# Second-layer biases of a top-2 mixture of experts: added once per token through turned weights, not laid into the PSUM bank ahead of each tile

## The chip, the cores and the metric

One Trainium2 chip, all 8 cores, one launch. Each core works on its own 4 of the 32 sequences with the same program. The metric is the device time of the slowest core in microseconds, the median of several runs.

## The reference

For each of 32 sequences of 375 tokens with 64 features: keep the 187 tokens of highest score, each times the sigmoid of its score (`h`); add an 8-head cosine attention with a relative bias (`h = h + attn(layernorm(h))`); add a mixture of experts. The last part is the one that matters here:

```
xn     = layernorm(layernorm(h)) * gamma + beta
logits = xn @ Wr + br                       # 8 experts
w_full = softmax over the top 2 logits, 0 for the other 6
y      = sum over e of w_full[e] * (gelu(xn @ W1[e] + b1[e]) @ W2[e] + b2[e])
out    = h + y
```

The tensors: `W1` 8 x 64 x 128, `W2` 8 x 128 x 64, `b2` 8 x 64, all float32. All eight experts are computed for all tokens, and the weights are applied afterwards. So the bias part of `y` is `w_full @ b2`, which is linear in the weights and doesn't depend on the hidden layer.

## The kernel before

A core's 4 sequences are 8 token tiles of 94 and 93 tokens (`m` = 0 to 7). The tokens sit on partitions in `hsel` (`h_tiles` is the same tensor by tile); it holds `h`. Every engine has its own program, in an order that is written out by hand, and waits on counting semaphores.

The expert stage overlaps the end of attention and goes in three chunks of tiles, `CHUNKS`: sequences 0 and 1 (4 tiles), sequence 2 (2 tiles), sequence 3 (2 tiles). For a chunk `c`:

- VectorE makes the normed tokens: `norm_moments`, `norm_step` (a root by Newton steps), `norm_tokens` (L898, L902) and `norm_parts` (L911, L913, which split them into two float16 parts in `xs`).
- TensorE transposes them into the PSUM bank `MA` (`transpose_normed`, L1345), and ScalarE or VectorE copies them to `xsT`. `route` (L1352) makes the logits, also in `MA`.
- VectorE makes the gate weights `wfull` in nine steps, `choose(c, 0)` to `choose(c, 8)`. The semaphore `gates[c]` counts them. The last one needs a tanh of ScalarE (`gate_weight`).
- TensorE computes the first layer in `first(b, e)` (L1361, both tiles of a sequence at once), ScalarE applies the gelu (L545) and writes `hT`. `first` may run three matmul groups ahead of the gelu.
- TensorE computes the second layer in `second(m, part)`: 4 experts per call, 64 columns of one 512-column bank for each expert. One float32 matmul shows as two records. Before part 0 of a tile, a float16 matmul of two rows of ones (`ones16`) with `b2rows` (high and low part of the biases) fills the bank with the 8 x 64 biases (L1382). The last tile is split into two banks of four experts each, with a bias matmul of 256 columns ahead of both (L1380).
- VectorE multiplies the bank by the weights (`weight`, L968, into `yw`), and GpSimd adds the eight experts' parts up in a tree of three adds (L372) and then adds `hsel` (L375, into `yo`). It does so for tiles 0 to 6 in order. Tile 7 is done by VectorE in eight multiply-adds out of PSUM (`accumulate`, L983), the first four of which need only the first bank.
- The sync queue (SP) stores the tiles in order (L306), tile 7 last.

TensorE's main loop runs over k = 0 to 15. It calls `second(k // 2, k % 2)`, then whatever else is due at that k, and then some `first` calls of later sequences: `project(3)` (the last attention output) and `transpose_normed(1)` after k = 0, `route(1)` after k = 1, `transpose_normed(2)` after k = 6, `route(2)` after k = 7.

The bias rows are made during attention: ScalarE copies `b2raw` to float16 (`high_biases`, L556), VectorE makes the two parts (`bias_rows`, L998 and L1000). They come from a 4 KB load.

Of the kernel before, what the change touches and what calls it, by code (L numbers as in the profile page):

```python
# [13 lines left out]
B_ALL, N, C = 32, 375, 64  # L14
# [73 lines left out]

def audio_tower(nc, x, small, weights, row_params, experts, w1_twice, w2_rows, b2_twice, rel_log, out):
    f32, f16, i32 = mybir.dt.float32, mybir.dt.float16, mybir.dt.int32  # L90
# [6 lines left out]
    with ctx:  # L97
# [6 lines left out]
        def sem(name):  # L104
# [75 lines left out]
        wr_raw, b1c = experts_p[:, 0:E], experts_p[:, E:2 * E]  # L180
        b2raw = sb("b2raw", [2, E * C])
        b2hi = sb("b2hi", [2, E * C], f16)
        part_sign = sb("part_sign", [2, 1])
        b2rows = sb("b2rows", [2, E * C], f16)
        ones16 = sb("ones16", [2, HALF], f16)
        wrs = sb("wrs", [128, 2, E], f16)
# [54 lines left out]
            gelu_done y_ready y_read y_sum y_out y_last out_done half_ready c_small c_weights c_rows  # L241
            m2b_scaled t1_act kT_zero low0_done sooner_done low_done b2_done b2_masked y_sums spare""".split()
        S = {n: sem(n) for n in names}
# [9 lines left out]
         c_small, c_weights, c_rows, m2b_scaled, t1_act, kT_zero, low0_done, sooner_done, low_done,  # L253
         b2_done, b2_masked, y_sums, spare) = [S[n] for n in names]
        gates = (gates0, gates1, gates2)
# [8 lines left out]
        def _(sp):  # L264
# [29 lines left out]
            sp.dma_start(w1raw[:, :, :].rearrange("p e h -> p (e h)"), w1_twice).then_inc(c_moe, 16)  # L294
            sp.dma_start(b2raw[:, :], b2_twice).then_inc(c_moe, 16)
            sp.dma_start(w2[:, :, :].rearrange("p e d -> p (e d)"), w2_rows).then_inc(c_moe2, 16)
# [15 lines left out]
        def _(pool):  # L312
# [55 lines left out]
            for m in range(POOL_TILES):  # L368
                pool.wait_ge(y_read, m + 1)
                for n, half in enumerate((4, 2, 1)):  # L370
                    passed(pool, y_sum, 3 * m + n)
                    nc.gpsimd.tensor_tensor(yw[:, m, 0:half, :], yw[:, m, 0:half, :], yw[:, m, half:2 * half, :],  # L372
                                            ALU.add).then_inc(y_sum, 1)
                pool.wait_ge(y_sum, 3 * m + 3)
                nc.gpsimd.tensor_tensor(yo[:, m // 2, m % 2, :], yw[:, m, 0, :], hsel[:, m // 2, m % 2, :],  # L375
                                        ALU.add).then_inc(y_out, 1)
# [3 lines left out]
        def _(act):  # L380
# [167 lines left out]
            def high_weights():  # L548

                act.wait_ge(c_moe, 16 * 3)  # L550
                nc.scalar.activation(w1s[:, :, 0, :], w1raw[:, :, :], ACT.Copy, scale=WSCALE)
                nc.scalar.activation(wrs[:, 0, :], wr_raw, ACT.Copy, scale=WSCALE).then_inc(experts_ready, 1)

            def high_biases():

                nc.scalar.activation(b2hi[:, :], b2raw[:, :], ACT.Copy).then_inc(b2_done, 1)  # L556

# [60 lines left out]
            exps(1, 3)  # L618
            high_biases()
            exps(1, 4)  # L620
# [37 lines left out]
            for b in range(B):  # L658
                for e in range(E):
                    gelu(b, e)  # L660
                    if b == 0 and e == E - 1:
                        gate_weight(0)
                    if b == 1 and e == 2:
                        experts_input(1)
                    if b == 2 and e == 6:
                        experts_input(2)
                    if b == 2 and e == 7:
                        gate_weight(1)
            gate_weight(2)


        @block.vector
        def _(dve):
# [12 lines left out]
            nc.vector.memset(qk_inv[:, 1, :], 1.0 / (KSCALE * KSCALE))  # L686
            nc.vector.memset(ones16[:, :], 1.0)
            nc.vector.memset(dist16[:, :, 0:1], 0.0)
# [283 lines left out]
            def accumulate(m):  # L972

                total = yo[:, m // 2, m % 2, :]
                for e in range(E):
                    if e == 0:
                        dve.wait_ge(half_ready, 1)
                    else:
                        dve.wait_ge(y_sums, e)
# [14 lines left out]

            def bias_rows():

                dve.wait_ge(b2_done, 1)
                nc.vector.tensor_scalar(b2raw[:, :], b2raw[:, :], ident[0:2, 1:2], None, ALU.mult).then_inc(b2_masked, 1)  # L998
                dve.wait_ge(b2_masked, 1)
                nc.vector.scalar_tensor_tensor(b2rows[0:2, :], b2hi[:, :], part_sign[:, :], b2raw[:, :], ALU.mult,  # L1000
                                               ALU.add).then_inc(b2_masked, 1)

# [12 lines left out]
            sum_score(0)  # L1015
            nc.vector.tensor_tensor(part_sign[:, :], ident[0:2, 0:1], ident[0:2, 1:2], ALU.subtract)
            gates_open(0, 1)
# [92 lines left out]
            split_max(2, 7)  # L1110
            bias_rows()

# [56 lines left out]
            for i in range(4, 8):  # L1169
                choose(2, i)  # L1170
            weight(1, 1)
            choose(2, 8)
            weight(2, 0)
            accumulate(2 * B - 1)


        @block.tensor
        def _(pe):
# [186 lines left out]
            def second(m, part):  # L1365
# [6 lines left out]
                if part == 0:  # L1372
# [183 lines left out]

            pe.wait_ge(c_moe2, 16)
            pe.wait_ge(experts_ready, 1)
            pe.wait_ge(low_done, 2)
            pe.wait_ge(b2_masked, 2)  # L1560
            pe.wait_ge(t1_out, 2 * B)
# [24 lines left out]
            for k in range(2 * 2 * B):  # L1586
# [60 lines left out]
```

## Time and profile before

| | us |
|---|---|
| median of 2 runs (102.73 and 102.84) | 102.79 |
| the profiled execution, its own time | 102.6 |
| its span on the slowest core (core 1) | 100.9 |
| spans of the 8 cores | 100.0 to 100.9 |
| busy: TensorE, VectorE, ScalarE, GpSimd | 90.7, 76.6, 58.1, 22.7 |
| mean granted TensorE clock | 0.990 to 1.000 |

All times in the rows are us from the start of the span. The 1.7 us between the span and the own time are outside what the engines show.

### The profile page before, as it was taken

Reading aid. Unit: us, or ns where it says so; the run is one execution under the profiler, and the core shown is the slowest. Engines: PE = TensorE matmul, PEld = TensorE weight load, DVE = VectorE, ACT = ScalarE, POOL = GpSimd, SP = SyncE. Lnnn points to the kernel's source line nnn. Section 1 sums busy time; section 2 is a strip of 40 time slices with the busy share of each in tenths; the row PEclk is TensorE's granted clock in tenths of the full one; section 3 lists DMA queues with packets and bytes.
Section 4 is the critical chain, followed back from the end, with each engine's and each line's share of the span. In section 5 each row is a group of like instructions: output and inputs, shape, how many; then the busy total and the mean of one; then the engine's idle time right before and its main releaser. Section 6 shows DMA issues by size and latency. Waiting matters only on the chain.

```text
span 100.9 us, 2534 instructions; the slowest of 8 cores (100.0 to 100.9 us)
## 1 busy us (share of the span) xinstructions
PE 90.7 (90%) x903; PEld 68.7 (68%) x903; DVE 76.6 (76%) x271; ACT 58.1 (58%) x152; POOL 22.7 (22%) x61
## 2 busy tenths in 40 slices
PE   0999999897999699999799999997988999999960
PEld 0685598697887387657585588645846988798840
DVE  5859987999899837784657656878696699997481
ACT  2984433174586756766986656357499655547000
POOL 6670020010040000031040000000000036588880
PEclk9999999999999999999999999999999999999997
DMA  1600264982000000000000000000000000000000
GB/s 48 140 30 0 59 126 112 220 229 102 6 3 0 0 0 6 0 0 3 0 0 6 0 0 0 6 0 0 0 0 6 0 3 10 7 12 19 12 9 19
DMA packets 4514, 3.02 MB, mean 30 GB/s; under 512 B 1251, under 2 KB 4243, under 8 KB 4501
## 3 DMA queue, kind: packets, MB, share of 16 engines
q1 hardware_dynamic: 4351, 2.81, 11.6%
q8 instruction: 7, 0.11, 0.4%
q10 hardware_dynamic: 150, 0.04, 0.2%
q14 instruction: 6, 0.05, 0.2%
HBM read 2.65 MB, written 0.21 MB: 28 GB/s over the span
## 4 chain that ended last, share of the span: by engine, by line
PE 65%; DVE 19%; ACT 7%; issue 4%; POOL 1%; POOLq 0%; ACTq 0%; DVEq 0%
PE s L1292 9%; PE s L1395 7%; PE s L1266 5%; PE s L1384 5%; PE MB L1312 5%; PE s L1296 4%; PE s L1268 4%; PE s L1361 2%; PE s L1412 2%; DVE yo L983 2%; PE s L1227 2%; DVE stack L851 2%; PE s L1187 2%; PE MB L1321 1%; PE MB L1384 1%
## 5 line engine op out<-in xcount | busy, mean ns | idle before, releaser
L851 DVE TENSOR_REDUCE stack<-s 94x2 f16<-94x374 f32 x32 | 16.9, 545 | 8.8 <-PE s L1268 8.5
L512 ACT ACTIVATE P<-s 94x376 f32<-94x376 f32 (+1 forms) x32 | 15.3, 480 | 12.7 <-PE s L1296 10.6
L372 POOL TENSOR_TENSOR yw<-yw 94x256 f32<-94x256 f32 (+2 forms) x21 | 10.6, 503 | 32.7 <-DVE yw L968 31.5
L1292 PE MATMUL s<-bias_k,flip 96*94 96x376 f16 (+1 forms) x64 | 15.7, 325 | 0.1
L1395 PE MATMUL s<-ident 128*128 128x128 f16 (+1 forms) x168 | 13.3, 237 | 2.3 <-POOL ident L318 2.3
L1395 PEld LDWEIGHTS s<-ident 128*128 128x128 f16 (+1 forms) x168 | 11.8, 110 | 3.3 <-POOL ident L318 2.3
L545 ACT ACTIVATE hT<-s,experts_p 128x188 f32<-128x188 f32 x32 | 11.1, 422 | 3.7 <-PE s L1361 3.6
L1266 PE MATMUL s<-bias_q,flip 96*94 96x374 f16 x32 | 10.7, 333 | 1.2 <-ACT kT L500 0.6
L1296 PE MATMUL s<-qT,kT 128*94 128x188 f16 (+1 forms) x64 | 10.4, 243 | 0.0
L1268 PE MATMUL s<-kT,qT 128*94 128x374 f16 x32 | 10.3, 323 | 0.0
L1384 PE MATMUL s<-w,hT 128*94 128x64 f32 x96 | 10.0, 249 | 0.0
L1384 PEld LDWEIGHTS s<-w,hT 128*94 128x94 f32 x96 | 8.8, 162 | 1.4 <-issue 1.1
L1296 PEld LDWEIGHTS s<-qT,kT 128*94 128x94 f16 (+1 forms) x64 | 7.8, 122 | 2.4
L1292 PEld LDWEIGHTS s<-bias_k,flip 96*94 96x94 f16 (+1 forms) x64 | 6.7, 124 | 2.6 <-issue 0.6
L351 POOL TENSOR_TENSOR stack<-qn,stack 94x128 f16<-94x128 f32 x6 | 2.4, 423 | 26.6 <-ACT stack L479 26.6
L1361 PE MATMUL s<-xsT,w1s 128*128 128x188 f16 x64 | 7.8, 245 | 0.3 <-ACT hT L545 0.3
L1312 PE MATMUL MB<-P,V 93*32 93x188 f32 (+1 forms) x128 | 8.0, 333 | 0.0
L1266 PEld LDWEIGHTS s<-bias_q,flip 96*94 96x94 f16 x32 | 3.9, 121 | 3.7 <-DVE stack L851 1.4
L1361 PEld LDWEIGHTS s<-xsT,w1s 128*128 128x128 f16 x64 | 5.1, 101 | 1.4 <-ACT hT L545 0.7
L730 DVE SCALAR_TENSOR_TENSOR flags<-s,sc,before 125x375 f16<-125x375 f32 x9 | 5.2, 605 | 0.4 <-PE s L1187 0.4
L737 DVE TENSOR_SCALAR onehot<-place,rank,gate 125x188 f32<-125x188 f32 x12 | 4.6, 421 | 0.0
L1312 PEld LDWEIGHTS MB<-P,V 93*32 93x32 f32 (+1 forms) x128 | 2.7, 108 | 2.6 <-issue 1.0
(188 smaller groups left out, 168.4 us busy)
## 6 DMA issues: line engine op xcount, KB each, us to landing
bias_k<-bias_scratch SPq DMA_DIRECT2D x2, 423.0 KB, 5.1
w1raw<-w_twice_dram SPq DMA_DIRECT2D x1, 512.0 KB
bias_q<-bias_scratch SPq DMA_DIRECT2D x1, 421.5 KB, 4.4
X<-in_x_dram SPq DMA_DIRECT2D x4, 90.0 KB, 3.0
w<-w_rows_dram SPq DMA_DIRECT2D x1, 256.0 KB, 7.0
out_dram<-yo SPq DMA_DIRECT2D x4, 23.5 KB
out_dram<-yo SPq DMA_DIRECT2D x4, 23.2 KB
w_all<-weights_dram SPq DMA_DIRECT2D x1, 65.0 KB
```

What stands on the lines that cost most here:

```text
L372: nc.gpsimd.tensor_tensor(yw[:, m, 0:half, :], yw[:, m, 0:half, :], yw[:, m, half:2 * half, :], ALU.add).then_inc(y_sum, 1)
L512: nc.scalar.activation(P[0:rows, pair, 2 * k:2 * k + 2, :].rearrange("p j l -> p (j l)"), s2[0:rows, 512 * k:512 * k + 2 * LQ], ACT.Exp, s ...
L545: nc.scalar.activation(hT[:, e, 2 * b:2 * b + 2, :].rearrange("p t l -> p (t l)"), layer1[n % 4][:, 0:LQ], ACT.Gelu, bias=b1c[:, e:e + 1], ...
L851: nc.vector.tensor_reduce(stack[:, b, half, 0, 2 * j:2 * j + 2, 24:25], s1[0:HALF, 512 * (n % 2):512 * (n % 2) + 2 * NSEL].rearrange("p (h ...
L1266: mm(o.rearrange("p (h m) -> p h m", h=2), flip16[:, :], bias_q[:, 2 * j:2 * j + 2, shear:shear + NSEL], start=True, stop=False)
L1268: mm(o.rearrange("p (h m) -> p h m", h=2), qT1[:, b, g, half * HALF:(half + 1) * HALF], kT[:, b, g, hh:hh + 2, 0:NSEL], start=False, stop= ...
L1292: mm(s2[0:rows, at:at + 2 * LQ].rearrange("p (h l) -> p h l", h=2), flip16[:, 0:rows], bias_k[:, part, h0:h0 + 2, shear:shear + LQ], start ...
L1296: last = mm(s2[0:rows, at + j * LQ:at + (j + 1) * LQ], kT[:, b, g, 2 * k + j, tile * HALF:tile * HALF + rows], qT2[:, g, :], start=False, ...
L1312: last = mm(MB[QW * hh:QW * hh + QW, g * LQ:(g + 1) * LQ], V[0:rows, b, tile, 4 * g + hh, :], P[0:rows, u, hh, :], start=tile == 0, stop=t ...
L1361: last = mm(layer1[n % 4][:, 0:LQ], w1s[:, e, part, :], xsT[:, 2 * b:2 * b + 2, :].rearrange("p t l -> p (t l)"), start=part == 0, stop=pa ...
L1384: last = mm(o[:, (e - at) * C:(e - at + 1) * C], hT[:, e, m, :], w2[:, e, :], start=False, stop=True, skip_group_check=True)
L1395: mm(bank[:, 0:128], operand[:, :], operand[:, :], start=True, stop=True)
```

## The change

The second layer's matmuls now write their bank afresh (`start=True`), with no bias ahead of them; `ones16`, `b2raw`, `b2hi`, `b2rows`, `part_sign` and what made them are gone. In their place the bias part `w_full @ b2` is computed once per chunk. TensorE transposes the chunk's `wfull` (94 tokens x 32 or 16 tile-and-expert columns) into `MA` (`weights_turned`), ScalarE copies it to `wT` (`weights_back`), TensorE multiplies it by a block-diagonal of the biases, float32, 256 or 128 columns (`bias_term`), and VectorE adds the result to `hsel` (`add_biases`, semaphore `b2_added`). GpSimd's last add of a tile waits for that of its chunk; so does `accumulate`, and `transpose_normed(c)` waits for the chunk before the previous one's, since all share the bank `MA`.

```
@@ gpsimd, per tile m
                 pool.wait_ge(y_sum, 3 * m + 3)
+                pool.wait_ge(b2_added, 1 if m < 4 else m // 2)
                 nc.gpsimd.tensor_tensor(yo[:, m // 2, m % 2, :], yw[:, m, 0, :], hsel[:, m // 2, m % 2, :],
@@ scalar
-            def high_biases():
-
-                nc.scalar.activation(b2hi[:, :], b2raw[:, :], ACT.Copy).then_inc(b2_done, 1)
+            def weights_back(c):
+
+                act.wait_ge(wT_ready, c + 1)
+                n = tiles(c) * E
+                nc.scalar.activation(wT[0:n, c, :], MA[0:n, 384:384 + HALF], ACT.Copy).then_inc(wT_out, 1)
...
-            high_biases()
...
             for b in range(B):
                 for e in range(E):
                     gelu(b, e)
+                    if b == 2 and e == 0:
+                        weights_back(0)
+                    if b == 3 and e == 2:
+                        weights_back(1)
...
             gate_weight(2)
+            weights_back(2)
@@ vector
-            def bias_rows():
...
+            def add_biases(c):
+
+                dve.wait_ge(b2_ready, c + 1)
+                t0, n = 2 * CHUNKS[c][0], tiles(c)
+                nc.vector.tensor_tensor(h_tiles[:, t0:t0 + n, :], h_tiles[:, t0:t0 + n, :],
+                                        MA[0:HALF, 0:n * C].rearrange("p (t d) -> p t d", d=C), ALU.add).then_inc(b2_added, 1)
...
-            bias_rows()
...
             norm_parts(2)
+            add_biases(0)
             weight(0, 2)
...
             for i in range(4, 8):
                 choose(2, i)
+            add_biases(1)
             weight(1, 1)
             choose(2, 8)
             weight(2, 0)
+            add_biases(2)
             accumulate(2 * B - 1)
@@ tensor
                 if c > 0:
                     pe.wait_ge(gates[c - 1], 1)
+                passed(pe, b2_added, c - 1)
...
-                if halves:
-                    mm(o[:, 0:(e1 - e0) * C], ones16[:, :], b2rows[:, e0 * C:e1 * C], start=True, stop=True)
-                elif part == 0:
-                    mm(o, ones16[:, :], b2rows[:, :], start=True, stop=True)
                 for e in range(e0, e1):
                     last = mm(o[:, (e - at) * C:(e - at + 1) * C], hT[:, e, m, :], w2[:, e, :],
-                              start=False, stop=True, skip_group_check=True)
+                              start=True, stop=True)
...
+            def weights_turned(c):
+
+                pe.wait_ge(gates[c], GATES)
+                pe.wait_ge(gates[min(c + 1, 2)], 1)
+                pe.wait_ge(xsT_out, min(c + 2, 3))
+                passed(pe, b2_added, c)
+                n = tiles(c) * E
+                nc.tensor.transpose(MA[0:n, 384:384 + HALF], wfull[:, chunk_tiles(c), :].rearrange("p t e -> p (t e)"),
+                                    ident[0:HALF, 0:HALF]).then_inc(wT_ready, 1)
+
+            def bias_term(c):
+
+                pe.wait_ge(wT_out, c + 1)
+                n = tiles(c)
+                mm(MA[0:HALF, 0:n * C], wT[0:n * E, c, :], b2_diag[0:n * E, 0:n * C], start=True,
+                   stop=True).then_inc(b2_ready, 1)
...
@@ tensor, main loop
+                if k in (3, 9, 12):
+                    weights_turned((3, 9, 12).index(k))
+                if k in (4, 10, 13):
+                    bias_term((4, 10, 13).index(k))
```

The load of 4 KB of bias rows becomes one of 32 KB (`b2_diag`, ahead of `w2` on the sync queue, and counted with it); ScalarE's wait for the expert weights counts two loads where it counted three.

## Rows read from the trace of the kernel before

**Rows 1.** Page, busy us (share of the span) and instructions of each engine
```profile
PE 90.7 (90%) x903; PEld 68.7 (68%) x903; DVE 76.6 (76%) x271; ACT 58.1 (58%) x152; POOL 22.7 (22%) x61
```
**Rows 2.** Timeline at 79.68, then two pieces of the chain: start, us, what
```profile
79.68 0.28 DVE L868 TENSOR_TENSOR hsel<-hsel,MB 94x128 f32<-94x128 f32 x1 [0.71 <-PE MB L1335]
...
87.30 0.26 PE MA L1345 x2
...
98.56 0.28 DVE yo L983
```
**Rows 3.** Timeline, TensorE, 83.1 to 85.6: start, us, engine, line, operation [idle before]
```profile
83.13 0.49 PE L1361 MATMUL s<-xsT,w1s 128*128 128x188 f16 x4
...
83.89 0.74 PEld L1384 LDWEIGHTS MB<-w,hT 128*94 128x94 f32 x8 [0.23 <-issue]
...
84.60 0.49 PE L1361 MATMUL s<-xsT,w1s 128*128 128x188 f16 x4
...
85.57 0.49 PE L1361 MATMUL s<-xsT,w1s 128*128 128x188 f16 x4
```
**Rows 4.** Timeline, the last tile
```profile
95.20 0.30 PE L1380 MATMUL s<-b2rows,ones 2*94 2x256 f16 x1
...
95.44 0.88 PE L1384 MATMUL s<-w,hT 128*94 128x64 f32 x8
...
96.35 0.28 DVE L983 SCALAR_TENSOR_TENSOR yo<-s,wfull,hsel 94x64 f32<-94x64 f32 x1 [0.29 <-PE s L1384]
```
**Rows 5.** Timeline, GpSimd: trees of tiles 1 and 2, last adds of tiles 4 and 6
```profile
84.99 1.70 POOL L372 TENSOR_TENSOR yw<-yw 94x256 f32<-94x256 f32 x3 [0.78 <-DVE yw L968]
...
87.92 1.66 POOL L372 TENSOR_TENSOR yw<-yw 94x256 f32<-94x256 f32 x3 [0.83 <-DVE yw L968]
...
93.73 0.31 POOL L375 TENSOR_TENSOR yo<-yw,hsel 94x64 f32<-94x64 f32 x1
...
97.90 0.32 POOL L375 TENSOR_TENSOR yo<-yw,hsel 94x64 f32<-94x64 f32 x1
```
**Rows 6.** Timeline, VectorE: chunk 1's steps, `choose(1, 0)`, chunk 2's steps
```profile
77.29 0.47 DVE L898 SCALAR_TENSOR_TENSOR n_z<-hsel,n_mv,rows_p 94x64 f32<-94x64 f32 x2
...
78.07 0.34 DVE L1012 COPY onT<-MB 64x188 f32<-64x188 f32 x1
...
78.33 0.21 DVE L911 CAST xs<-n_x 94x128 f16<-94x128 f32 x1
...
78.79 0.18 DVE L959 SCALAR_TENSOR_TENSOR wfull<-th,mask 94x32 f32<-94x32 f32 x1
...
82.07 0.16 DVE L927 SCALAR_TENSOR_TENSOR lg<-MA,rows_p 94x16 f32<-94x16 f32 x1
...
84.84 0.96 DVE L898 SCALAR_TENSOR_TENSOR n_z<-hsel,n_mv,rows_p 94x64 f32<-94x64 f32 x2
...
87.17 0.67 DVE L968 TENSOR_TENSOR yw<-MB,wfull 94x512 f32<-94x512 f32 x1
```
**Rows 7.** Timeline, earlier: an f32 matmul, two transposes, an add of 94x256
```profile
38.96 0.81 PE L1227 MATMUL s<-w_all,xnT 65*94 65x192 f32 x4
39.62 0.32 PE L1266 MATMUL s<-bias_q,flip 96*94 96x374 f16 x1
...
44.05 0.41 DVE L821 TENSOR_TENSOR qn<-qkv,qk_factor 94x256 f32<-94x256 f32 x1
...
60.90 0.33 PE L1328 MATMUL MB<-ident,on 94*64 94x94 f32 x2
...
61.06 0.32 PE L1266 MATMUL s<-bias_q,flip 96*94 96x374 f16 x1
```
**Rows 8.** Timeline, the sync queue's last store
```profile
98.87 0.25 SPq L306 DMA_DIRECT2D out_dram<-yo  x1
```
**Rows 9.** Timeline, attention: the bias rows' making, and the wait behind it
```profile
49.29 0.61 ACT L556 ACTIVATE b2hi<-b2raw 2x512 f16<-2x512 f32 x1
...
59.05 0.55 DVE L851 TENSOR_REDUCE stack<-s 94x2 f16<-94x374 f32 x1 [0.82 <-PE s L1268]
```

More of the change, by code:

```diff
@@ L86, in held, with audio_tower @@
     eng.sem_inc(spare, 1)
-def audio_tower(nc, x, small, weights, row_params, experts, w1_twice, w2_rows, b2_twice, rel_log, out):
+def audio_tower(nc, x, small, weights, row_params, experts, w1_twice, w2_rows, b2_blocks, rel_log, out):
     f32, f16, i32 = mybir.dt.float32, mybir.dt.float16, mybir.dt.int32
@@ L180, in audio_tower @@
         wr_raw, b1c = experts_p[:, 0:E], experts_p[:, E:2 * E]
[L181 to L185, printed above, removed]
+        b2_diag = sb("b2_diag", [MAXTILES * E, MAXTILES * C])
+        wT = sb("wT", [MAXTILES * E, len(CHUNKS), HALF])
         wrs = sb("wrs", [128, 2, E], f16)
@@ L241, in audio_tower @@
             gelu_done y_ready y_read y_sum y_out y_last out_done half_ready c_small c_weights c_rows
-            m2b_scaled t1_act kT_zero low0_done sooner_done low_done b2_done b2_masked y_sums spare""".split()
+            m2b_scaled t1_act kT_zero low0_done sooner_done low_done y_sums wT_ready wT_out b2_ready
+            b2_added spare""".split()
         S = {n: sem(n) for n in names}
@@ L253, in audio_tower @@
          c_small, c_weights, c_rows, m2b_scaled, t1_act, kT_zero, low0_done, sooner_done, low_done,
-         b2_done, b2_masked, y_sums, spare) = [S[n] for n in names]
+         y_sums, wT_ready, wT_out, b2_ready, b2_added, spare) = [S[n] for n in names]
         gates = (gates0, gates1, gates2)
@@ L294, in _ @@
             sp.dma_start(w1raw[:, :, :].rearrange("p e h -> p (e h)"), w1_twice).then_inc(c_moe, 16)
-            sp.dma_start(b2raw[:, :], b2_twice).then_inc(c_moe, 16)
+            sp.dma_start(b2_diag[:, :], b2_blocks).then_inc(c_moe2, 16)
             sp.dma_start(w2[:, :, :].rearrange("p e d -> p (e d)"), w2_rows).then_inc(c_moe2, 16)
@@ L548, in high_weights @@
             def high_weights():
-                act.wait_ge(c_moe, 16 * 3)
+                act.wait_ge(c_moe, 16 * 2)
                 nc.scalar.activation(w1s[:, :, 0, :], w1raw[:, :, :], ACT.Copy, scale=WSCALE)
                 nc.scalar.activation(wrs[:, 0, :], wr_raw, ACT.Copy, scale=WSCALE).then_inc(experts_ready, 1)
-            def high_biases():
-                nc.scalar.activation(b2hi[:, :], b2raw[:, :], ACT.Copy).then_inc(b2_done, 1)
+            def weights_back(c):
+                act.wait_ge(wT_ready, c + 1)
+                n = tiles(c) * E
+                nc.scalar.activation(wT[0:n, c, :], MA[0:n, 384:384 + HALF], ACT.Copy).then_inc(wT_out, 1)
             empty_values()
@@ L686, in _ @@
             nc.vector.memset(qk_inv[:, 1, :], 1.0 / (KSCALE * KSCALE))
-            nc.vector.memset(ones16[:, :], 1.0)
             nc.vector.memset(dist16[:, :, 0:1], 0.0)
@@ L976, in accumulate @@
                     if e == 0:
+                        dve.wait_ge(b2_added, len(CHUNKS))
                         dve.wait_ge(half_ready, 1)
@@ L993, in low_weights @@
                                                ALU.subtract).then_inc(low_done, 1)
-            def bias_rows():
[L997 to L1001, printed above, removed]
+            def add_biases(c):
[3 more added lines that the diff above has]
+                                        MA[0:HALF, 0:n * C].rearrange("p (t d) -> p t d", d=C), ALU.add).then_inc(b2_added, 1)
             def attention_out(b):
@@ L1015, in _ @@
             sum_score(0)
-            nc.vector.tensor_tensor(part_sign[:, :], ident[0:2, 0:1], ident[0:2, 1:2], ALU.subtract)
             gates_open(0, 1)
@@ L1554, in _ @@
             logits(b, 6)
-            pe.wait_ge(c_moe2, 16)
+            pe.wait_ge(c_moe2, 16 * 2)
             pe.wait_ge(experts_ready, 1)
             pe.wait_ge(low_done, 2)
-            pe.wait_ge(b2_masked, 2)
             pe.wait_ge(t1_out, 2 * B)
@@ L1631 @@
     w2_rows = given("ffn_W2").transpose(1, 0, 2).reshape(HID, E * C)
-    b2_twice = np.tile(given("ffn_b2").reshape(1, E * C), (2, 1))
+    b2_blocks = np.zeros((MAXTILES * E, MAXTILES * C), np.float32)
+    for tile in range(MAXTILES):
+        b2_blocks[tile * E:(tile + 1) * E, tile * C:(tile + 1) * C] = given("ffn_b2")
     laid = {"small": small, "weights": weights, "row_params": rows, "experts": experts, "w1_twice": w1_twice,
-            "w2_rows": w2_rows, "b2_twice": b2_twice, "rel_log": rel_log}
+            "w2_rows": w2_rows, "b2_blocks": b2_blocks, "rel_log": rel_log}
     nc = bacc.Bacc("TRN2", target_bir_lowering=False, num_devices=CORES)
```

## Prediction

> **What bounds the kernel now.** I read the page's busy table first, then the chain of work that ended last, then the timeline from 76 us to the end. In the busy table the reader is to see that TensorE holds 90.7 of 100.9 us [rows 1]. That is an average. The chain shows what the change can touch: it runs over TensorE almost to the end of attention, crosses to VectorE at 79.68 (the add of the last batch's attention output, after 0.71 us of waiting for `project`), stays on VectorE until `norm_parts(2)` releases `transpose_normed(2)` at 87.30, goes back to TensorE, and ends in eight VectorE adds of `accumulate(7)`, the last at 98.56 [rows 2]. So inside the expert stage TensorE and VectorE take turns, and a saving on one counts only as far as the other lets it. GpSimd is on no part of that chain. It still ends late: its last add to `yo` is done at 97.90 + 0.32 = 98.22, against 98.56 + 0.28 = 98.84 on VectorE [rows 2, 5]. It has 0.62 us of slack, and this number decides the case.
>
> **TensorE, removed.** Eight tiles lose their bias matmul (seven of 512 columns, and 2 x 256 for the last). I price one by the distance between starts, not by the length of its record. With the bias, `first` at 83.13 to `first` at 84.60 is 1.47 us; without it, 84.60 to 85.57 is 0.97 us, for the same two kinds of work [rows 3]. One bias costs 0.50 us, of which 512 / 2.4 GHz = 0.21 is streaming. The rest is around it: the weight load behind it started 0.23 us late with nothing to wait for [rows 3]. In the last tile one piece costs at least 95.44 - 95.20 = 0.24 [rows 4], about 0.30 with the same edges. All together 6 x 0.50 + 0.42 (tile 6, which follows another `second`) + 2 x 0.30 = 4.0 us.
>
> The row shows 0.23 us of idle weight loading behind the two-row matmul. The Trainium skill, TensorEngine Tiling (Array Packing), section Tiling Modes, Key Properties, says that changing the tiling mode drains TensorE; the trace agrees with a gap there. By that rule the new matmuls, which contract over 32 or 16 rows, would pay their drains as well, and the change would trade nine such visits for six, which speaks against taking the whole 4.0 us as gain.
>
> **TensorE, added.** Three `bias_term`: a 192-column f32 matmul takes (39.62 - 38.96) / 2 = 0.33 us [rows 7]; so 256 columns take 0.44 and 128 take 0.22. To each I add 0.20 to 0.29 us, what the old bias cost beyond its streaming (0.30 less 0.11 for a 256-column piece, 0.50 less 0.21): 0.68, 0.46, 0.46. Three `weights_turned`: the transposes of L1328 take (61.06 - 60.90) / 2 = 0.08 us each [rows 7], and the same edges give 0.28 to 0.37; I take 0.35. No row shows an f32 transpose with only 32 or 16 stationary columns, so its end could lie at 0.08 without edges and at 0.6 if it pays the edges twice. Sum 1.60 + 1.05 = 2.65, net gain on TensorE about 1.3 us, between 0.6 and 2.2. It is spread over places and won't arrive as one piece.
>
> **Waits that come with it.** (1) `weights_turned(0)` after step k = 3 waits for `choose(1, 0)`, which ran at 82.07 [rows 6] while step 3 ended near 83.1; both move forward together, so about 0.4 us of margin stay. (2) ScalarE gets three copies of `wT` in gelu's queue (I take 0.2 to 0.3 us, the lower end of what a small step takes in these rows). They lie between gelus whose matmuls are three ahead, and `bias_term` comes a step (0.97 us) later, so I cost them at nothing; uncovered they would be 0.3 each. (3) `transpose_normed(2)` must now wait for `add_biases(0)` as well, as they share bank MA. It sits right behind `norm_parts(2)` on VectorE: 0.42 us by the 94x256 add of L821 [rows 7] on the path that releases TensorE. (4) `add_biases(1)`, 0.28 by the add of the same size at 79.68 [rows 2], fits in VectorE's wait for tile 5. `add_biases(2)` lies before `accumulate(7)`; VectorE waited 0.29 us there [rows 4], so it costs at most some tenths. (5) GpSimd's last add for tile 0 waits for `add_biases(0)`, and everything behind it on GpSimd's in-order queue waits too: the trees of tiles 1 to 6.
>
> **The step that I think decides.** Before, GpSimd was through with tile 0 when the tree of tile 1 began at 84.99 [rows 5]. After, GpSimd stands still from its first tree until `add_biases(0)` is done. Then six whole tiles are still to do. A tile takes (93.73 + 0.31 - 87.92) / 3 = 2.04 us [rows 5], with VectorE busy beside it, so 6 x 2.04 = 12.24 us. If `add_biases(0)` ends at time S, GpSimd is done at S + 0.08 + 0.32 + 12.24 = S + 12.6; the 0.08 is the hand-over from VectorE's 87.17 + 0.67 to GpSimd's 87.92 [rows 5, 6]. That beats 98.84 only for S under 86.2.
>
> Where is S? VectorE's part begins 0.48 us earlier: with the first bias gone `second(0, 0)` starts at 78.0, not 78.43, and `project` and the attention add follow (79.68 becomes 79.2). It loses nothing on the way up to `norm_tokens(2)`, so that starts at 84.84 - 0.48 = 84.36. Now the relief. The same two steps with GpSimd idle took 78.07 - 77.29 = 0.78 and 78.79 - 78.33 = 0.46, together 1.24 us; from 84.84 to 87.17, beside the tree of tile 1, they took 2.33 [rows 6]. As GpSimd will be waiting then, I take 1.24: `norm_parts(2)` is through at 85.6, `add_biases(0)` at 86.0. TensorE must have given its product by then: 78.0, then steps 0 to 4 without bias, with `weights_turned(0)` and `bias_term(0)`, come to about 84.2. It has, with 1.8 us to spare. So S = 86.0, between 85.7 (the add at the 0.28 us of the 94x128 adds, and all shorter steps in between too) and 87.1 (no relief: 87.17 - 0.48 + 0.42).
>
> What the rows show is that `norm_tokens` took twice as long beside GpSimd. The Trainium skill, SBUF — State Buffer, section SBUF: two separate sides, says that a VectorE instruction with two SBUF inputs and a GpSimd one that reads SBUF hold their shared ports exclusively, so that the later one waits. By that rule `add_biases`, with one input in PSUM, isn't slowed, and S stays; were it slowed like `norm_parts`, S would be some 0.3 later.
>
> **The sum.** GpSimd ends at 86.0 + 12.6 = 98.6. The sync queue stores tile 6 and then tile 7, each issue 0.25 us [rows 8]: 98.65 to 98.90, and tile 7's at about 98.93 instead of 98.87. TensorE and VectorE: `transpose_normed(2)` at 86.15 instead of 87.30 (-1.15), then -0.5 (tiles 4 and 5), -0.4 (tile 6), -0.3 (tile 7), against +0.35 +0.46 +0.35 +0.46 for the turned weights and biases of chunks 1 and 2, less what waits for gelu or for `choose(2, 8)` eat (0.2 to 0.4): the adds of `accumulate(7)` end at 98.0, 0.8 us earlier. This gain doesn't reach the end, since tile 6 of GpSimd and its store come after. Net +0.06, so span 101.0 and own time 102.7; the profiled execution took 102.6 where the median of the runs is 102.79, so I add 0.2: 102.9 us.
>
> **Edits that I cost at nothing.** ScalarE's 0.61 us for `b2hi` lay at 49.29, where the next exponential waited for TensorE; VectorE's two bias rows (1.2 us) ended before a wait of 0.82 us at 59.05 [rows 9]. The masks and ones at the start lie beside TensorE's own filler. The 32 KB of `b2_diag` load at 17 us and are needed after 70. If the 0.61 on ScalarE was felt after all, attention ends up to 0.3 us earlier, and with it everything.
>
> **The rivals.** (a) Slower: no relief. If VectorE's 2.33 us are its own (or TensorE delivers `bias_term(0)` late), S is 87.1, GpSimd ends at 99.7, stores follow, and the time is 102.79 + 1.1 = 103.9. It decides from S over 86.2. For: GpSimd's tree of tile 0 overlapped other VectorE steps too, and I take the relief from one pair of stretches. Against: the same instruction at 77.29 and 84.84. (b) Faster: GpSimd isn't last, because the attention stage or the VectorE stretch comes out still earlier or a tile takes under 2.0 us; then the 0.8 us of TensorE and VectorE show: 102.0. For: slack on both sides is tenths. Against: six tiles of a full queue. (c) The change saves TensorE nothing: if the short f32 matmuls pay double edges, the net gain is under 0.6, `transpose_normed(2)` comes at 86.6, and with a late tail the time is 103.3.
>
> **Chances.** Forecast 0.47, (a) 0.22, (b) 0.13, (c) 0.12, and 0.06 for what stands in none of them. The range goes from 101.9 (b) to 104.1 (a with 0.2 for the unknown transpose). About 2% (2.06 us) is what a measurement of this kernel can tell from no change; none of the cases reaches it. What stands in none could: TensorE, ScalarE and VectorE holding each other up over bank MA (0.04), or a gain in attention that I don't see (0.02).
>
> **What the profile would show.** Right: GpSimd idle from about 83.3 to 86.1, then without a gap to 98.6; `yo` of tile 6 after VectorE's last add; the steps of `norm_tokens(2)` at 0.2 us apart; `transpose_normed(2)` released by `add_biases(0)` near 86.1; no `second` step with a bias ahead of it. Wrong: GpSimd with gaps late (then it isn't the bound), `add_biases(0)` beyond 86.5, or TensorE waiting in `bias_term` for ScalarE.

## The result and the profile after

Median 103.10 us in 18 runs against 102.74 us in 17 runs of the kernel before: ratio 1.004, 95% interval 1.0028 to 1.0051. That is 0.4 us more, clear of noise and far under 2%. The prediction said 102.9 us, 101.9 to 104.1. The two medians count every execution; ratios and intervals, here and below, leave out those in which cores of one die are held up and those over 1.5% above the kernel's fastest.

Profiles are read on the slowest core, which is core 7 here and was core 1 before. The cores of one execution reach the last attention add (L868 before, L872 after) up to 0.8 us apart before and 1.2 us apart after, so below I compare distances between events of one core rather than their times.

The busy table of the changed kernel: TensorE has 1.8 us less to do than in [rows 1], and the span is 0.5 us longer.

```profile
PE 88.9 (88%) x903; PEld 68.5 (68%) x903; DVE 74.9 (74%) x270; ACT 58.1 (57%) x154; POOL 22.4 (22%) x61
```

First, its timeline on VectorE and GpSimd around the new wait (start, us, engine, line, operation, idle before and who ended it). These rows answer to [rows 5] and [rows 6].

```profile
84.45 0.47 DVE L902 SCALAR_TENSOR_TENSOR n_z<-hsel,n_mv,rows_p 94x64 f32<-94x64 f32 x2
84.84 0.47 DVE L906 SCALAR_TENSOR_TENSOR n_x<-n_z,n_y,rows_p 94x64 f32<-94x64 f32 x2
...
85.60 0.29 DVE L917 TENSOR_TENSOR xs<-n_x,xs 94x128 f16<-94x128 f32 x1
85.81 0.41 DVE L1004 TENSOR_TENSOR hsel<-hsel,MA 94x256 f32<-94x256 f32 x1
...
86.36 0.32 POOL L374 TENSOR_TENSOR yo<-yw,hsel 94x64 f32<-94x64 f32 x1 [2.85 <-DVE hsel L1004]
86.36 0.24 PE L1351 MATMUL MA<-ident,xs 94*128 94x94 f16 x2 [0.21 <-DVE hsel L1004]
86.44 0.33 PE L1367 MATMUL s<-xsT,w1s 128*128 128x188 f16 x2
```

GpSimd stood still for 2.85 us. In that time VectorE got from the start of `norm_tokens(2)` to that of `add_biases(0)` in 85.81 - 84.45 = 1.36 us, where it had taken 2.33 beside GpSimd [rows 6], with the same instructions. `add_biases(0)` was done at 86.22 (0.22 later than the S of the prediction), and it released both TensorE and GpSimd.

Then the end, same view and kernel:

```profile
94.46 0.32 POOL L374 TENSOR_TENSOR yo<-yw,hsel 94x64 f32<-94x64 f32 x1
...
95.44 2.17 DVE L988 SCALAR_TENSOR_TENSOR yo<-s,wfull,yo 94x64 f32<-94x64 f32 x7
96.45 0.32 POOL L374 TENSOR_TENSOR yo<-yw,hsel 94x64 f32<-94x64 f32 x1
96.73 1.64 POOL L370 TENSOR_TENSOR yw<-yw 94x256 f32<-94x256 f32 x3
98.45 0.32 POOL L374 TENSOR_TENSOR yo<-yw,hsel 94x64 f32<-94x64 f32 x1
98.79 0.71 SPq L304 DMA_DIRECT2D out_dram<-yo  x2
```

VectorE's last add ends at 95.44 + 2.17 = 97.61. GpSimd's ends at 98.77, 1.16 us later; in the kernel before it ended 0.62 us earlier than VectorE's. Only then are two stores issued, one behind the other, in 0.71 us, where the last one alone took 0.25 [rows 8]. The chain of the changed kernel says the same: from `add_biases(0)` to the end it stays on GpSimd.

```profile
85.89 0.34 DVE hsel L1004
86.37 0.31 POOL yo L374
86.68 0.69 POOL yw L370
...
98.05 0.31 POOL yw L370
98.41 0.35 POOLq L97
```

TensorE, the rows that answer to [rows 3]: the three new kinds of work of chunk 0, and the steps around them.

```profile
81.34 0.49 PE L1367 MATMUL s<-xsT,w1s 128*128 128x188 f16 x4
81.67 0.81 PE L1386 MATMUL s<-w,hT 128*94 128x64 f32 x8
82.31 0.25 PE L1400 MATMUL MA<-ident,wfull 94*32 94x94 f32 x1
82.39 0.49 PE L1367 MATMUL s<-xsT,w1s 128*128 128x188 f16 x4
82.72 0.81 PE L1386 MATMUL MB<-w,hT 128*94 128x64 f32 x8
83.45 0.67 PE L1407 MATMUL MA<-b_diag,wT 32*94 32x256 f32 x2
84.05 0.50 PE L1367 MATMUL s<-xsT,w1s 128*128 128x188 f16 x4
```

`weights_turned(0)` costs 82.39 - 82.31 = 0.08 us. `bias_term(0)` makes 84.05 - 82.72 = 1.33 us of what is 0.64 without it (85.57 - 84.60 = 0.97 in [rows 3] less 0.33 for the `first` group): 0.69 us.

### The profile page after: what moved, and what is told of

It reads as the page before. It is cut to its first block, busy times and chain, and to the rows that moved or that the text cites. A ratio compares the mean times of both kernels' runs of the same rounds, so it can differ in the third digit from the quotient of the medians.

```text
span 101.4 us, 2547 instructions; the slowest of 8 cores (100.2 to 101.4 us)
## 1 busy us (share of the span) xinstructions
PE 88.9 (88%) x903; PEld 68.5 (68%) x903; DVE 74.9 (74%) x270; ACT 58.1 (57%) x154; POOL 22.4 (22%) x61
## 3 DMA queue, kind: packets, MB, share of 16 engines
HBM read 2.68 MB, written 0.21 MB: 28 GB/s over the span
## 4 chain that ended last, share of the span: by engine, by line
PE 56%; DVE 16%; POOL 12%; ACT 7%; issue 5%; POOLq 1%; ACTq 0%; DVEq 0%
POOL yw L370 9%; PE s L1297 9%; PE s L1414 8%; PE s L1271 5%; PE MB L1317 4%; PE s L1301 4%; PE s L1273 4%; PE s L1431 3%; PE s L1232 2%; DVE stack L855 2%; POOL yo L374 2%; PE s L1192 2%; PE MB L1326 1%; DVE len_v L807 1%; DVE yw L972 1%
## 5 line engine op out<-in xcount | busy, mean ns | idle before, releaser
L972 DVE TENSOR_TENSOR yw<-s,wfull 94x512 f32<-94x512 f32 x5 | 3.4, 684 | 1.2 <-PE s L1386 1.1
```

## The experiments

**What the tail looks like in all kernels.** Before the single runs, one table from the profiles of all of them, as several verdicts hang on it. "Last add" is the end of VectorE's last `accumulate` add and of GpSimd's last add to `yo`; "tail" is the span less the later of the two. All rows are of core 0; the other cores of a kernel have the same tail within 0.15 us. Times of different kernels in this table can't be subtracted from each other, as the cores start attention at different times; the tails and the distance between the two last adds can.

| kernel | VectorE's last add | GpSimd's last add | span | tail | ratio to before (interval) |
|---|---|---|---|---|---|
| before | 98.38 | 97.76 | 100.4 | 2.02 | |
| changed | 96.70 | 97.86 | 100.5 | 2.64 | 1.004 (1.0028 to 1.0051) |
| e1_no_wait | 98.64 | 98.13 | 100.7 | 2.06 | 1.006 (1.0037 to 1.0082) |
| e2_wait_alone | 98.43 | 98.67 | 101.3 | 2.63 | 1.0052 (1.0033 to 1.007) |
| e3_no_bias | 97.70 | 97.79 | 100.4 | 2.61 | 0.9947 (0.9921 to 0.9973) |
| e4_tile5 | 96.71 | 96.61 | 99.2 | 2.49 | 0.9913 (0.9886 to 0.994) |
| e5_tile56 | 96.91 | 95.88 | 98.9 | 1.99 | 0.9858 (0.984 to 0.9876) |
| e6_full_rows | 97.19 | 97.42 | 100.1 | 2.68 | 0.9954 (0.9938 to 0.997) |
| e7_combined | 97.59 | 97.24 | 99.9 | 2.31 | 0.9882 (0.9857 to 0.9907) |
| e8_no_bias_awake | 96.35 | 97.22 | 99.9 | 2.68 | 0.9932 (0.9913 to 0.995) |
| e9_tile56_rows | 96.36 | 96.00 | 98.6 | 2.24 | 0.9847 (0.9829 to 0.9865) |
| e10_stores_swapped | 97.15 | 98.30 | 100.5 | 2.20 | 0.9972 (0.9955 to 0.9989) |

The tail is 2.0 to 2.1 us where tile 6 was done 0.5 us or more ahead of tile 7, and 2.6 to 2.7 where tile 6 came last and two stores followed each other. Between them it slides: 2.2 to 2.3 with 0.35 us between the two adds, 2.5 with 0.1.

**e1_no_wait.** The wait goes; the product is added into a tensor that nobody reads (biases left out).

```
+        hb = sb("hb", [HALF, 2 * B, C])
...
-                pool.wait_ge(b2_added, 1 if m < 4 else m // 2)
...
-                nc.vector.tensor_tensor(h_tiles[:, t0:t0 + n, :], h_tiles[:, t0:t0 + n, :],
+                nc.vector.tensor_tensor(hb[:, t0:t0 + n, :], h_tiles[:, t0:t0 + n, :],
```

> The changed kernel, but the bias product is added into a tensor of its own that nobody reads, so GpSimd's last adds wait for nothing (the biases are left out of the output). TensorE, ScalarE and VectorE have the same instructions. Theory (GpSimd's wait both delays its queue and relieves VectorE): GpSimd's tree of tile 1 comes back beside VectorE's norm_tokens(2) and norm_parts(2), that stretch grows from 1.3 to about 2.3 us, transpose_normed(2) is released 1.0 us later than in the changed kernel, accumulate(7) ends near 98.6 instead of 97.6 and after GpSimd; ratio to before about 0.997. Rival 1 (the wait delays only GpSimd, VectorE's gain is its own): the stretch stays at 1.3 us and the time falls by 1.2 us, ratio 0.988. Rival 2 (GpSimd isn't what ends late): no change against the changed kernel, ratio 1.004.

Ratio 1.006. All eight cores show `norm_tokens(2)` at 0.96 us again instead of 0.47, and 1.98 us from its start to the second part of `norm_parts(2)`, as in the kernel before; it was 1.15 in the changed kernel. So VectorE's relief does come from GpSimd's standing still, and this run's rival 1 is out. GpSimd ended first again, as the theory said. But the time should have been 0.997, not 1.006. The windows of two cores of the same execution show why (busy us of the engines in each stretch, then the granted clock):

```profile
core 1: us, PE busy (x) PEld busy (x) DVE busy (x) ACT busy (x) POOL busy (x), PEclk, DMA share, GB/s
84.00:87.00 3.00, 1.74 (x23) 1.63 (x22) 2.93 (x9) 1.33 (x4) 1.87 (x4) 1.00 0.04 8
87.00:91.00 4.00, 4.00 (x40) 3.97 (x39) 3.49 (x10) 1.90 (x6) 3.21 (x7) 0.71 0.07 16
91.00:95.00 4.00, 3.99 (x37) 3.55 (x35) 2.67 (x8) 2.11 (x7) 2.25 (x6) 0.86 0.04 10
```
```profile
core 2: us, PE busy (x) PEld busy (x) DVE busy (x) ACT busy (x) POOL busy (x), PEclk, DMA share, GB/s
84.00:87.00 3.00, 2.21 (x25) 1.97 (x24) 2.93 (x9) 1.45 (x4) 1.86 (x4) 1.00 0.04 8
87.00:91.00 4.00, 3.54 (x47) 3.57 (x48) 3.83 (x11) 2.27 (x8) 2.69 (x6) 1.00 0.06 12
91.00:95.00 4.00, 3.98 (x41) 3.42 (x40) 2.75 (x9) 1.99 (x7) 3.47 (x9) 1.00 0.06 14
```

TensorE was ahead and had to wait for `transpose_normed(2)`:

```profile
86.87 0.24 PE L1351 MATMUL MA<-ident,xs 94*128 94x94 f16 x2 [1.26 <-DVE hb L1004]
```

Some 1.8 us after that wait had ended, with TensorE at work again, two of the eight cores went on for some 3 us at the lower clock, 1.2 GHz; the other six, which had waited as long, stayed at 2.4 GHz. Core 1 was granted 1.00 of the clock up to 88.5 us, 0.50 from 89 to 92, and 1.00 again from 93; that is why its rows above show 0.71 and 0.86. On core 1 the way from `transpose_normed(2)` to the start of `accumulate(7)` took 97.26 - 86.87 = 10.39 us, and as long on core 4, the other of the two; on core 2, whose clock stayed at 2.4 GHz, 96.26 - 87.46 = 8.80. These two cores have spans of 101.8 and 101.6, the rest at most 100.8, and the slowest core is the time. The twelve executions fit this: in the only one in which no core's mean granted clock was under 0.990, the time was 102.34 us, which is 0.996 of the kernel before, near the 0.997 I had expected; the other eleven took 103.17 to 103.50.

**e2_wait_alone.** The kernel before with one wait more, and the right output.

```
                 pool.wait_ge(y_sum, 3 * m + 3)
+                if m == 0:
+                    pool.wait_ge(norm_steps, normed(3))
```

> The kernel before with one wait added and nothing else: GpSimd's last add of tile 0 waits until norm_parts(2) is done. Theory: the stretch of norm_tokens(2) and norm_parts(2) shrinks from 2.33 to about 1.25 us though no instruction of VectorE changed; GpSimd then has six full tiles of 2.04 us left and ends 12.6 us after norm_parts(2), near 98.8, instead of 98.2. TensorE reaches transpose_normed(2) at about 87.05 at the earliest, so it gains only 0.2 us. Ratio 0.998 to 1.003. Rival (VectorE's stretch is slow by itself): stretch stays 2.3 us, GpSimd ends at 99.9, ratio 1.010 to 1.013.

Ratio 1.0052, over the range that I gave (0.998 to 1.003). The mechanism came as said: `norm_tokens(2)` fell from 0.96 to 0.47 us on all cores though nothing of VectorE's changed, and GpSimd ended last, 0.24 us behind VectorE's last add. On core 0:

```profile
84.62 0.47 DVE L900 SCALAR_TENSOR_TENSOR n_z<-hsel,n_mv,rows_p 94x64 f32<-94x64 f32 x2
...
86.20 0.32 POOL L377 TENSOR_TENSOR yo<-yw,hsel 94x64 f32<-94x64 f32 x1 [2.53 <-DVE xs L915]
...
98.36 0.31 POOL L377 TENSOR_TENSOR yo<-yw,hsel 94x64 f32<-94x64 f32 x1
```

The 2.63 us of tail are what I had left out. GpSimd's last add came 98.67 - 79.54 = 19.13 us behind the attention add, 0.59 later than the 97.76 - 79.22 = 18.54 of the kernel before, but no later than VectorE's 98.38 - 79.22 = 19.16 there. So this kernel loses nothing up to the last add and 0.61 us in the tail: the wait costs it by putting tile 6 last, with two stores behind each other (e10_stores_swapped, below, shows what their order does). One wait thus makes a slowdown as large as that of the changed kernel without any of its other parts. Of the changed kernel's gains, the one ahead of the attention add reaches the end; what TensorE and VectorE gain behind it lies under GpSimd's full queue.

**e3_no_bias.** The kernel before without its nine bias matmuls (biases left out).

```
-                if halves:
-                    mm(o[:, 0:(e1 - e0) * C], ones16[:, :], b2rows[:, e0 * C:e1 * C], start=True, stop=True)
-                elif part == 0:
-                    mm(o, ones16[:, :], b2rows[:, :], start=True, stop=True)
...
-                              start=False, stop=True, skip_group_check=True)
+                              start=True, stop=True)
```

> The kernel before without its nine bias matmuls (the second layer's biases are left out), all else the same: the most that any version of the change could gain. My sum says TensorE is relieved of 4.0 us. Theory: VectorE's chain starts 0.48 us earlier and is still slowed by GpSimd, so transpose_normed(2) comes at 86.8; behind it TensorE gains 1.7 us more and accumulate(7) ends near 96.9; GpSimd, full from tile 2 on, ends at 97.6 and becomes last: ratio about 0.988 to 0.990. Rival (the bias matmuls cost only their streaming of 0.21 us): the total is 1.7 us on TensorE and 0.6 behind transpose_normed(2), ratio 0.993 to 0.995.

Ratio 0.9947, at the rival's figure, but not by the rival's mechanism. From `transpose_normed(2)` to the first add of `accumulate(7)` the kernel before takes 96.35 - 87.30 = 9.05 us. Here the three cores that kept 2.4 GHz take 7.41 (core 6: 94.40 - 86.99), 1.64 us less, which is the price that I gave (1.7). The five others waited for the same transpose, as core 0 does,

```profile
86.17 0.26 PE L1345 MATMUL MA<-ident,xs 94*128 94x94 f16 x2 [1.61 <-DVE xs L913]
```

and then ran at the lower clock for a while, and need 95.22 - 86.17 = 9.05 again. The three had waited 1.61 us as well, so the wait alone doesn't decide it. GpSimd's last add is last on all eight cores, and the tail is the long one. But it comes 19.23 us behind the attention add on the five and 18.37 on the three, because tile 5's weight kept GpSimd waiting on the five. On core 0:

```profile
93.75 1.64 POOL L372 TENSOR_TENSOR yw<-yw 94x256 f32<-94x256 f32 x3 [0.70 <-DVE yw L968]
```

The five had reached the attention add 0.5 to 1.3 us ahead of the three (78.56 on core 0, 79.38 on core 6), and so both groups end together: all spans lie between 100.0 and 100.4. In these executions, taking all bias work off TensorE gains half a per cent. They are three of twelve, 102.06 to 102.25 us. Six of the others took 103.6 to 103.8, more than the kernel before, each with one or two cores of 101.9 to 102.1 us at a mean granted clock of 0.958 or 0.959. The trace is of one of the three, so what held those cores up isn't shown.

**e4_tile5.** The changed kernel; VectorE takes two levels of tile 5's tree, the adds of 94x256 and 94x128, counted by a semaphore of their own.

```
@@ vector
             choose(2, 8)
+            add_up(5)
             weight(2, 0)
@@ gpsimd
-                for n, half in enumerate((4, 2, 1)):
+                for n, half in enumerate((4, 2, 1)[skip:]):
```

> The changed kernel with the first two levels of tile 5's tree (94x256 and 94x128) moved from GpSimd to VectorE, in the 1.05 us in which VectorE waited for tile 6. Theory (GpSimd's full queue sets the end): GpSimd ends 1.2 us earlier, near 97.6, level with accumulate(7); ratio to before about 0.993, to the changed kernel 0.989. Rival (the end is set by TensorE or by the stores): no change, ratio 1.004. If the two adds don't fit beside GpSimd, VectorE's weight of tile 6 comes up to 0.5 us late and half of the gain is lost.

Ratio 0.9913. GpSimd and VectorE end level as expected. GpSimd's last add comes 18.15 us behind the attention add where it was 19.40 in the changed kernel, VectorE's then 18.25, and the kernel is 1.3% faster than the changed one. So that queue did set the end.

**e5_tile56.** The same, and the first level of tile 6's tree behind `add_biases(2)` on VectorE.

> e4_tile5 with the first level of tile 6's tree on VectorE as well, ahead of accumulate(7). Theory: VectorE, whose last add was level with GpSimd's in e4_tile5, ends 0.3 us later and becomes last alone; ratio 0.992 to 0.995, no better than e4_tile5. Rival (GpSimd still sets the end by its 0.1 us and the store behind it): 0.986 to 0.989.

Ratio 0.9858: my theory for this run is wrong, and the time is just under the rival's range (0.986 to 0.989). Of the rival's reason, the store is the half that counted. VectorE did end later, by 0.2 us, but the store of tile 6 was then out of the way of tile 7's, and the tail fell from 2.49 to 1.99. Its last rows on core 0:

```profile
95.57 0.31 POOL L380 TENSOR_TENSOR yo<-yw,hsel 94x64 f32<-94x64 f32 x1
```
```profile
96.94 0.25 SPq L304 DMA_DIRECT2D out_dram<-yo  x1
```

**e6_full_rows.** The kernel before; bias matmuls on 128 rows, 126 of them zeros.

```
-        b2rows = sb("b2rows", [2, E * C], f16)
-        ones16 = sb("ones16", [2, HALF], f16)
+        b2rows = sb("b2rows", [128, E * C], f16)
+        ones16 = sb("ones16", [128, HALF], f16)
...
+            nc.vector.memset(b2rows[:, :], 0.0)
```

> The kernel before with the bias matmuls given 128 rows (126 of them zeros) where they had 2, so they read the same columns as before. My price of 0.50 us a bias holds 0.21 of streaming and 0.29 around it. Theory (the 0.29 is TensorE's change of tiling between 2 rows and 128): `first` to `first` over a bias falls from 1.47 to about 1.20 us, nine times, 2.2 us less on TensorE, of which 0.25 ahead of transpose_normed(2) by the earlier project and about 0.9 behind it; ratio to before 0.990 to 0.993. Rival (the 0.29 comes from the change between float16 and float32 matmuls, or belongs to a 512-column matmul): 1.47 stays, ratio 1.000.

On core 0:

```profile
82.20 0.49 PE L1363 MATMUL s<-xsT,w1s 128*128 128x188 f16 x4
82.52 0.38 PE L1384 MATMUL MB<-b2rows,ones 128*94 128x512 f16 x1
82.74 0.80 PE L1386 MATMUL MB<-w,hT 128*94 128x64 f32 x8
83.38 0.49 PE L1363 MATMUL s<-xsT,w1s 128*128 128x188 f16 x4
```

`first` to `first` over a bias is 83.38 - 82.20 = 1.18 us, where it was 1.47 [rows 3]. The instruction reads as many columns, in the same type, between the same neighbours, and costs 0.21 instead of 0.50. So 0.29 us of each bias came from its using two rows between neighbours that use 128, and this run's rival is out, as the matmul is still float16 between float32 ones. The Trainium skill, TensorEngine Tiling (Array Packing), section Tiling Modes, Key Properties, says that changing the tiling mode drains TensorE. The trace agrees with such a loss around each two-row matmul, of 0.29 us, though it shows no drain as such. The time fell only to 0.9954, less than I said, because VectorE's last add came 1.0 us sooner and GpSimd's, with the long tail, then stood behind it.

**e7_combined.** e4_tile5 with all three levels of tile 5 on VectorE and `bias_term` on 128 rows.

> The changed kernel with all three levels of tile 5's tree on VectorE, and with bias_term on 128 rows (zeros below wT and b2_diag). e4_tile5 left GpSimd and VectorE ending level; this takes 0.35 us more from GpSimd and some 0.2 us each from two bias_term on TensorE's path. Theory (both ends must move together): ratio to before 0.988 to 0.990, against 0.991 for e4_tile5. Rival (VectorE's third add waits for GpSimd and delays the weight of tile 6): no better than e4_tile5, 0.991 to 0.994.

Ratio 0.9882, in the range of the theory. `bias_term` of 128 columns fell to 0.25 us (89.76 - 89.51 between starts on core 1), from 0.48 in the changed kernel. VectorE's three adds beside GpSimd took 1.71 us and held the weight of tile 6 by 0.1 us. It can't be told apart from e4_tile5, nor from e5_tile56, as the intervals overlap; so the run doesn't settle between theory and rival.

**e8_no_bias_awake.** e3_no_bias with TensorE kept busy (biases left out).

```
                 if k == 6:
+                    pe.wait_ge(y_read, 2)
+                    keep_awake(24, bank=s2[:, 0:512])
                     transpose_normed(2)
```

> e3_no_bias (biases left out) with 24 idle matmuls of 128 columns on a free bank ahead of transpose_normed(2), in the 1.6 us for which TensorE waited there. In e3_no_bias five cores then went on at a granted clock of 1.2 GHz for some 3 us, and transpose_normed(2) to accumulate(7) took 9.05 us there against 7.41 on the three others. Theory (the wait loses the clock, and the clock costs e3_no_bias its gain): no core falls to 1.2 GHz, all take 7.4 us, GpSimd is last on all; ratio 0.986 to 0.990 against 0.9947. Rival (the clock falls for another reason, or isn't what e3_no_bias's time hangs on): ratio stays 0.994.

The first half came as said: no core lost its clock before 95 us, and all eight take 7.40 or 7.41 us from `transpose_normed(2)` to `accumulate(7)`, and 18.36 to 18.40 from the attention add to the last add. The second half didn't: 0.9932, and its interval overlaps e3_no_bias's. In e3_no_bias the low clock cost five cores 0.86 us up to the last add (19.23 against 18.37), but they were the ones that had started earlier, and the cores that started last had kept 2.4 GHz. So the clock is what slowed e1_no_wait, but not what set the slowest core in the executions behind e3_no_bias's ratio. None of the six executions here looks like the six of e3_no_bias at 103.6 to 103.8 us: five took 101.7 to 102.2, one 105.07.

**e10_stores_swapped.** The changed kernel, tile 7 stored ahead of tile 6.

```
-            for m in range(2 * B):
+            for m in (0, 1, 2, 3, 4, 5, 7, 6):
```

> The changed kernel with one thing different: the sync queue stores tile 7 ahead of tile 6. In all eight cores of the kernel before, 2.0 us lie between the last add and the end of the span; in the changed kernel, e2_wait_alone and e6_full_rows, where tile 6 is done last and two stores follow each other at once, 2.6 to 2.7. Theory (the 0.6 us are the second store, queued behind the first): 2.0 us of tail again, GpSimd's end unchanged, ratio to before 0.997 to 0.999 against 1.004, so the changed kernel is level with the one before or just faster. Rival (the tail is longer because GpSimd finished last, whatever the order): 2.6 stays, ratio 1.004.

Ratio 0.9972, interval 0.9955 to 0.9989: the changed kernel's slowdown is gone, and the order of two stores is all that was edited. GpSimd is last as before, by 1.15 us, with one store behind it. The last two stores on core 0:

```profile
97.18 0.25 SPq L304 DMA_DIRECT2D out_dram<-yo  x1
```
```profile
98.33 0.24 SPq L304 DMA_DIRECT2D out_dram<-yo  x1
```

On the mean of the eight cores the tail is 2.18, against 2.64 in the changed kernel and 2.03 in the one before. So the two stores in a row cost the changed kernel 0.46 of its 0.61 us of tail. The ratio fell by 0.007, which is 0.7 us. Of the 0.2 us above those 0.46, 0.15 may be chance: in the profiled execution the cores reach the attention add that much earlier on the mean (78.65 against 78.80), long before the stores that were swapped.

**e9_tile56_rows.** e5_tile56 with `bias_term` on 128 rows, the kernel with the lowest ratio here.

> e5_tile56 (two levels of tile 5's tree and one of tile 6's on VectorE) with bias_term on 128 rows. VectorE is last in e5_tile56, and its last stretch follows TensorE's half_ready. Theory: three bias_term take 0.15 to 0.2 us less each, two of them on TensorE's last stretch, so VectorE ends 0.2 to 0.3 us earlier if its two adds of tile 5 (1.4 us beside GpSimd) don't hold it: ratio 0.983 to 0.986 against 0.9858. Rival (VectorE is held by its own adds, as in e7_combined): 0.986 to 0.988.

Ratio 0.9847, median 101.17 us, in the range of the theory. VectorE's last add came 0.44 us earlier, counted from the attention add, but to within 0.36 us of GpSimd's, and 0.25 us of the tail came back, so e5_tile56 and this one can't be told apart.

## Why the prediction came out as it did

- **Size and sign.** I forecast no change that can be told (102.9 us, +0.1 on the median then shown); it was +0.36. It lies in the range, between the forecast and rival (a), and no nearer to the forecast than to rival (c). What speaks for the forecast is its mechanism, below, and not the time.
- **The deciding step**, GpSimd's wait for `add_biases(0)` and six full tiles after it, is shown: in the chain after, by e2_wait_alone (the wait alone moves GpSimd's end by 0.59 us and gives 1.0052), and by e4_tile5 (1.25 us taken off that queue give 1.3%). From `add_biases(0)` to GpSimd's last add I had 12.6 us; it took 98.77 - 86.22 = 12.55.
- **The relief of VectorE** is shown, by e2_wait_alone with the wait alone and by e1_no_wait without it. I had 1.24 us for the stretch; it took 1.15 + 0.21 = 1.36 to the start of `add_biases(0)`. Rival (a), no relief, is out. Its other half, `bias_term(0)` coming late, is out too: it was done at 83.45 + 0.67 = 84.12, ahead of `add_biases(0)` at 85.81. `add_biases(0)` took 0.41 us but ran while GpSimd stood still, so it doesn't test whether GpSimd slows an add with one input in PSUM. `weight` does, which has one input there as well: 0.69 us with GpSimd idle and 0.68 beside its tree, both on core 7 after. The Trainium skill, SBUF — State Buffer, section SBUF: two separate sides, counts only VectorE instructions with two SBUF inputs, and those in a two-port mode, as blocked by GpSimd; these rows agree.

```profile
81.09 0.69 DVE L972 TENSOR_TENSOR yw<-s,wfull 94x512 f32<-94x512 f32 x1
...
87.51 0.68 DVE L972 TENSOR_TENSOR yw<-s,wfull 94x512 f32<-94x512 f32 x1
```

- **The step that failed: "tile 7's at about 98.93 instead of 98.87".** I took a second store behind the first to cost one more issue of 0.25 us. It costs 0.71 - 0.24 = 0.47 us on the queue, and the tail grows from 2.02 to 2.64 on core 0: 0.62 us, where my sum holds 0.30 (tile 7's issue 0.06 us later although GpSimd's last add, at 98.6, comes 0.24 us earlier than VectorE's 98.84 did). The other terms came out. The attention add starts at 78.80 on the mean of the eight cores, against 79.28 before: 0.48 earlier, as forecast. From it to the last add there are 98.77 - 79.37 = 19.40 us after and 98.84 - 79.68 = 19.16 before: 0.24 more, as by the forecast's 98.6 - 79.2. So -0.48 + 0.24 + 0.62 = +0.38, measured +0.36 (and the mean span of the eight cores grew from 100.48 to 100.85); with 0.30 in place of 0.62 it is my +0.06. I had read one store's row, and it was one that stood alone. e10_stores_swapped ties 0.46 of the 0.62 to the order of the stores; the rest is open.
- **TensorE, removed.** 0.50 us for a bias is confirmed by what is left when it is away: 1.64 us behind `transpose_normed(2)` in e3_no_bias against 1.7. Its split in 0.21 of streaming and 0.29 around it is confirmed by e6_full_rows (0.29). The 0.42 for tile 6 is checked by no run of its own.
- **TensorE, added.** `bias_term` 0.69 against 0.68 expected, for 128 columns 90.92 - 89.80 - 0.64 = 0.48 against 0.46. On 128 rows (e7_combined, core 0) the two cost 83.81 - 82.70 - 0.64 = 0.47 and 90.68 - 89.79 - 0.64 = 0.25, so 0.22 and 0.23 of them came from the short contraction, as I had priced it. `weights_turned` was mis-sized: 0.08 us against 0.35. It pays nothing around it, though its 32 columns are few. Two of the three lie behind `transpose_normed(2)`, which makes 0.54 us. This is nearly all by which VectorE's last add came sooner than forecast: 97.61 - 79.37 = 18.24 us behind the attention add, and not 98.0 - 79.2 = 18.8. It was hidden under GpSimd's queue, so that this miss left no mark on the time.
- **The gain that was forecast not to reach the end** didn't: VectorE's last add came 0.92 us earlier, counted from the attention add (18.24 against 19.16), under a queue that ended 1.16 us later still.
- **Rival (b)**, GpSimd not last, is out in this kernel and is what e5_tile56 makes true. **Rival (c)**, no saving on TensorE, is out: it wanted `transpose_normed(2)` at 86.6, 7.4 us behind the attention add, and it came at 86.36 - 79.37 = 6.99, where the forecast had 86.15 - 79.2 = 6.95.
- **Costed at nothing**, rightly as far as the profile shows: up to the last VectorE step ahead of `project` (L861 before, L865 after) nothing moved, as it starts at 76.68 before and 76.71 after on the mean of the eight cores, so that the 0.61 us taken off ScalarE were not felt. The ScalarE copies took 0.24 us each, and TensorE didn't wait for them: `bias_term(0)` starts 83.45 - 82.72 = 0.73 us after the `second` ahead of it, where the next step starts after 0.64 anyhow.

Left open: why two of eight cores lost the clock in e1_no_wait and five in e3_no_bias after waits of 1.3 and 1.6 us, and the others not; what happened in the executions of e3_no_bias at 103.6 to 103.8 us; and how the tail of e10_stores_swapped comes to 2.2 rather than 2.0.

## What to carry to other kernels

A new wait on an engine that is off the critical path is priced by what is queued behind it until the end: count the engine's remaining work after the wait and compare with the end, here six tiles of 2.04 us. Look also at what that engine's stop does for its neighbour, and read the last stores' issue rows for what happens when two fall together; the order in which two results come out was worth 0.46 us here, nearly as much as taking all bias matmuls away gained in its best executions. When TensorE's saving ends in a wait, ask what becomes of it there: in two kernels some cores lost the clock behind it. And where one core's loss doesn't show in the time, look whether another core had started later: the slowest core alone sets it.

## What the runs showed of the hardware that I had not expected

- Two output stores issued one behind the other take 0.63 to 0.71 us on the queue where one takes 0.25, and put the end 2.64 us behind the last add where it is 2.03 (means of the eight cores, after and before). With the same two results stored the other way round it is 2.18.
- TensorE waiting 1.3 to 1.6 us ahead of a transpose was followed, about 2 us later, by some 3 us at a granted clock of 1.2 GHz on two and on five of eight cores, 1.6 us longer for the same 7.4 or 8.8 us of work. With 24 matmuls of 128 columns in the gap no core showed it before its last matmuls.
- A two-row matmul between matmuls of 128 rows cost 0.29 us more than the same columns on 128 rows, zeros included; an f32 matmul on 32 or 16 rows cost 0.22 and 0.23 us more than on 128. An f32 transpose with 32 stationary columns cost 0.08 us and nothing around it.
- GpSimd at work on SBUF doubled VectorE's steps with two SBUF operands (0.96 against 0.47 us for two), on all cores and in every kernel here in which it was at work then.
